# A fused graph block: attention scores of two batches in one go, a new order of the loop, whole o and y in the last six batches

## What was changed

Scores are made for both batches of a pair in one stretch of 32 matmuls, the even batch in the left half of each score bank and the odd batch in the right half. VectorE's mask of the odd batch waits for the exponentials of the even one, since both are in one bank. The loop makes one pass for a pair: 25 passes for t = 8 to 56, and ahead of and behind it the steps are written out. TensorE's order inside is new; the lists of the other engines are ordered anew as well. For batches 58 to 63, ScalarE copies o and y whole to SBUF in float32, VectorE makes no low part, and the product with the (centred) float32 weights is two float32 matmuls in place of six of split parts.

```diff
+            def o_whole(b):
+                act.wait_ge(pv_done, b + 1)
+                nc.scalar.activation(o_t[:, b % PR], oy_bank[:, 0:D].rearrange("p (c n) -> p c n", c=KC),
+                                     ACT.Copy).then_inc(ot_made, 1)
...
                 dve.wait_ge(s_done[j], b + 1)
+                if b % 2 == 1:
+
+                    dve.wait_ge(exp_done[j], b)
                 for c in range(KC):
-                    s = s_bank[j][:, c * N:c * N + N]
+                    s = s_bank[j][:, D * (b % 2) + N * c:D * (b % 2) + N * c + N]
...
-            def scores_of(b):
+            def scores_of(b, count):
+
                 p = b // 2
-                if b == 0:
-                    pe.wait_ge(first_made, 2)
-                else:
-                    pe.wait_ge(kq_made, 2 * p + 2)
-                for c in range(KC):
-                    for j in (1, 0, 3, 2):
-                        if c == 0 and b >= 1:
+                pe.wait_ge(kq_made, 2 * p + 2)
+                for a, c in itertools.product(range(b, b + count), range(KC)):
+                    for j in (0, 2, 1, 3):
+                        if a == b and c == 0 and b >= 1:
                             pe.wait_ge(exp_done[j], b)
-                        last = nc.tensor.matmul(s_bank[j][:, c * N:c * N + N], q_t[32 * j:32 * j + 32, p % PR, c, b % 2],
-                                                k_t[32 * j:32 * j + 32, p % PR, c, b % 2], start=True, stop=True)
-                        if c == KC - 1:
-                            last.then_inc(s_done[j], 1)
+                        first = D * (a % 2) + N * c
+                        last = nc.tensor.matmul(s_bank[j][:, first:first + N], q_t[32 * j:32 * j + 32, p % PR, c, a % 2],
+                                                k_t[32 * j:32 * j + 32, p % PR, c, a % 2], start=True, stop=True)
+                        if a == b + count - 1 and c == KC - 1:
+                            last.then_inc(s_done[j], count)
 
...
+            def product_whole(dest, rows, weights):
+                for c in range(KC):
+                    last = nc.tensor.matmul(dest, rows[:, c], weights[:, c], start=c == 0, stop=c == KC - 1)
+                return last
+
+            def project_whole(b):
+                pe.wait_ge(ot_made, b - WHOLE_O + 1)
+                product_whole(w_bank[:, 0:D], o_t[:, b % PR], wproj_c).then_inc(proj_done, 1)
+
+            def transform_whole(b):
+                pe.wait_ge(yt_made, b - WHOLE_Y + 1)
+                product_whole(v_bank[:, 0:D], y_t[:, b % PR], wgnn_c).then_inc(w_done, 1)
+
...
-            for t in range(5, B - 3):
-                scores_of(t)
-                if t >= 6:
-                    pe.wait_ge(u_made, t - 5)
-                else:
-                    pe.wait_ge(pt_made[1], t - 2)
-                values_of(t + 2)
-                pe.wait_ge(ot_lo_made, t - 2)
-                aggregate(t - 5)
-                pe.wait_ge(pt_made[0], t - 1)
-                k_or_q(t + 2, 0)
-                pe.wait_ge(v_made, t + 3)
-                transpose_probs(1, v_bank, t - 2)
-                k_or_q(t + 2, 1).then_inc(kq_done, 1)
-                pe.wait_ge(t_made, t - 3)
-                project(t - 3)
-                pe.wait_ge(pt_made[1], t - 1)
-                transform(t - 5)
-                pe.wait_ge(kq_made, t + 3)
-                transpose_probs(0, kq_bank, t - 1)
-                pe.wait_ge(yt_lo_made, t - 4)
-                attend(t - 2)
+            for t in range(8, B - 6, 2):
+                pe.wait_ge(pt_made[0], t - 3)
+                k_or_q(t, 0)
+                pe.wait_ge(ot_lo_made, t - 4)
+                aggregate(t - 7)
+                k_or_q(t, 1).then_inc(kq_done, 1)
+                pe.wait_ge(v_made, t + 1)
+                transpose_probs(1, v_bank, t - 4)
+                pe.wait_ge(t_made, t - 5)
+                project(t - 5)
+                pe.wait_ge(kq_made, t + 1)
+                transpose_probs(0, kq_bank, t - 3)
+                pe.wait_ge(pt_made[1], t - 3)
+                transform(t - 7)
+                pe.wait_ge(yt_lo_made, t - 6)
+                attend(t - 4)
+                pe.wait_ge(pt_made[0], t - 2)
+                k_or_q(t + 1, 0)
+                pe.wait_ge(u_made, t - 6)
+                values_of(t + 1)
+                k_or_q(t + 1, 1).then_inc(kq_done, 1)
+                pe.wait_ge(ot_lo_made, t - 3)
+                aggregate(t - 6)
+                pe.wait_ge(v_made, t + 2)
+                transpose_probs(1, v_bank, t - 3)
+                pe.wait_ge(t_made, t - 4)
+                project(t - 4)
+                pe.wait_ge(kq_made, t + 2)
+                transpose_probs(0, kq_bank, t - 2)
+                pe.wait_ge(pt_made[1], t - 2)
+                transform(t - 6)
+                pe.wait_ge(yt_lo_made, t - 5)
+                attend(t - 3)
+                scores_of(t, 2)
+                pe.wait_ge(u_made, t - 5)
+                values_of(t + 2)
```

More of the change, by code:

```diff
@@ new lines, in _ @@
+            bias_x1(0)
+            tu_power(1)
+            x_t_low(5)
+            o_power(2)
+            normalise_probs(0, 5)
+            normalise_probs(1, 4)
+            for t in range(8, B - 6, 2):
+                bias_x1(t - 7)
+                add_beta(t + 1)
+                normalise_probs(1, t - 3)
+                x_t_high(t // 2 + 2)
+                tu_power(t - 6)
+                o_power(t - 5)
+                normalise_probs(0, t - 2)
+                bias_x1(t - 6)
+                normalise_probs(1, t - 2)
+                tu_power(t - 5)
+                add_beta(t + 2)
@@ L274, in _ @@
[L274 to L278, removed]
+            normalise_probs(1, 55)
+            add_beta(59)
+            x_t_high(31)
+            bias_x1(51)
+            tu_power(52)
+            o_power(53)
+            normalise_probs(0, 56)
+            normalise_probs(1, 56)
+            tu_power(53)
+            o_power(54)
+            add_beta(60)
+            bias_x1(52)
+            add_beta(61)
+            normalise_probs(0, 57)
@@ new lines, in _ @@
+            normalise_probs(1, 57)
+            bias_x1(53)
+            x_t_low(31)
+            o_power(55)
+            tu_power(54)
+            normalise_probs(0, 58)
+            normalise_probs(1, 58)
+            o_power(56)
+            add_beta(62)
+            bias_x1(54)
+            tu_power(55)
+            normalise_probs(0, 59)
+            normalise_probs(1, 59)
+            o_power(57)
+            bias_x1(55)
+            tu_power(56)
+            bias_x1(56)
+            o_power(58)
@@ L419, in _ @@
[L419 to L426, removed]
+            exps(1, 3)
+            o_factor(0)
+            o_high_part(1)
+            evict_values(6)
+            exps(2, 3)
+            exps(0, 3)
+            evict_k_or_q(5)
+            exps(3, 3)
+            evict_probs(1, v_bank, 2)
+            evict_probs(0, kq_bank, 2)
@@ new lines, in _ @@
+            exps(3, 5)
+            evict_k_or_q(7)
+            exps(0, 5)
+            exps(2, 5)
+            o_high_part(3)
+            evict_probs(0, kq_bank, 4)
+            o_factor(2)
+            for t in range(8, B - 6, 2):
+                evict_values(t)
+                exps(0, t - 2)
+                exps(2, t - 2)
+                y_high_part(t - 7)
+                evict_k_or_q(t)
+                evict_probs(1, v_bank, t - 4)
+                exps(1, t - 2)
+                evict_probs(0, kq_bank, t - 3)
+                exps(0, t - 1)
+                o_high_part(t - 4)
+                exps(3, t - 2)
+                o_factor(t - 5)
+                evict_values(t + 1)
+                exps(1, t - 1)
+                evict_k_or_q(t + 1)
+                y_high_part(t - 6)
+                evict_probs(1, v_bank, t - 3)
+                exps(3, t - 1)
+                exps(2, t - 1)
+                normalise_u(t - 8)
+                normalise_u(t - 7)
@@ new lines, in _ @@
+            evict_probs(1, v_bank, 54)
+            evict_k_or_q(58)
+            y_high_part(51)
+            exps(2, 56)
+            evict_probs(0, kq_bank, 55)
+            evict_values(59)
+            exps(0, 56)
+            o_high_part(54)
+            o_factor(53)
+            evict_probs(1, v_bank, 55)
+            exps(1, 57)
+            exps(3, 57)
+            exps(0, 57)
+            evict_k_or_q(59)
+            exps(2, 57)
+            y_high_part(52)
+            evict_probs(0, kq_bank, 56)
@@ new lines, in _ @@
+            evict_values(60)
+            o_factor(54)
+            o_high_part(55)
+            exps(3, 58)
+            exps(0, 58)
+            exps(1, 58)
+            y_high_part(53)
+            evict_k_or_q(60)
+            evict_probs(1, v_bank, 56)
+            exps(2, 58)
+            evict_probs(0, kq_bank, 57)
+            exps(0, 59)
+            o_high_part(56)
+            o_factor(55)
+            evict_values(61)
+            exps(3, 59)
+            exps(2, 59)
```

(289 more changed lines are left out.)

517 lines of the change are left out of this document (242 added, 275 removed).

## The computation

```python
q, k, v = split(x @ w_qkv)                              # 64 batches, 8 heads, 128 x 32
attn = softmax(where(adj == 0, -inf, q @ k.T * 32 ** -0.5))
o = (attn @ v) @ w_proj + b_proj
x1 = layernorm(x + o + layernorm(o) * gamma + beta)     # last axis
y = adj @ x1
out = layernorm(x1 + y @ w_gnn + b_gnn)
```

## Where the time went without the edit

| what | value |
| --- | --- |
| time, median of 3 runs (lowest, highest) | 433.98 us (433.46, 434.24) |
| profiled execution: own time, span | 433.81 us, 432.0 us |
| busy over the span: TensorE, ScalarE, VectorE, GpSimd | 97%, 91%, 91%, 83% |
| chain of work that ended last | TensorE 90%, ScalarE 5%, VectorE 2% |
| 200 to 300 us: TensorE, ScalarE, VectorE, GpSimd busy | 100.00, 95.70, 94.09, 86.97 us |
| weight loads ahead of the scores (64 batches): idle before them, in all | 12.8 us |
| start of the scores in two loop steps that follow each other | 199.66 and 205.97 us |
| 400 to 410, 410 to 420, 420 to 432 us: TensorE busy | 7.81, 6.67, 5.25 us |
| granted TensorE clock, 0 to 420 us and 420 to 432 us | 1.00 and 0.59 |

### Profiler output for the unedited kernel

How to read it: one execution, slowest core, us unless ns; L and a number is a source line. 1 busy time by engine, 2 the same in 40 slices (tenths; PEclk the granted TensorE clock), 3 DMA queues, 4 the chain that set the end, 5 groups by cost and what they waited for, 6 DMA issues and landing times.

```text
span 432.0 us, 14822 instructions
## 1 busy us (share of the span) xinstructions
PE 417.5 (97%) x4760; PEld 381.7 (88%) x4760; DVE 392.8 (91%) x2016; ACT 393.8 (91%) x1544; POOL 357.9 (83%) x461
## 2 busy tenths in 40 slices
PE   9999999999999999999999999999999999999763
PEld 8888999999999999999999999999999999998653
DVE  4789999999999999999999999999999999999993
ACT  4999999999999999999999999999999999998952
POOL 4579888889888888988888898888889888878763
PEclk9999999999999999999999999999999999999995
DMA  8711122122122122212212221221221210100002
GB/s 232 220 50 51 39 74 61 53 75 76 49 63 77 51 63 74 62 53 75 75 53 61 74 69 44 75 75 51 64 75 51 64 50 27 44 20 15 12 27 74
DMA packets 24828, 28.08 MB, mean 65 GB/s; under 512 B 2224, under 2 KB 20656, under 8 KB 24752
## 3 DMA queue, kind: packets, MB, share of 16 engines
q1 hardware_dynamic: 24752, 27.14, 21.3%
HBM read 18.74 MB, written 8.39 MB: 63 GB/s over the span
## 4 chain that ended last, share of the span: by engine, by line
PE 90%; ACT 5%; DVE 2%; POOL 1%; issue 1%; POOLq 0%; DVEq 0%
PE v_bank L827 23%; PE kq_bank L827 19%; PE w_bank L827 10%; PE s_bank L869 9%; PE oy_bank L887 8%; PE oy_bank L903 6%; PE kq_bank L877 6%; PE v_bank L877 6%; ACT probs L324 2%; PE w_bank L820 1%; ACT probs_t L346 1%; POOL probs L181 1%; PE kq_bank L848 1%; ACT o_t_hi L351 0%; DVE u_sb L618 0%
## 5 line engine op out<-in xcount | busy, mean ns | idle before, releaser
L324 ACT ACTIVATE probs<-s_bank,neg_max 128x128 f32<-128x128 f32 x512 | 186.3, 401 | 0.6 <-DVE neg_max L561 0.6
L181 POOL TENSOR_TENSOR probs<-probs,row_inv 128x512 f32<-128x512 f32 x128 | 133.9, 1047 | 3.9 <-DVE row_inv L569 3.8
L561 DVE CUSTOM_DVE_ANT_0 s_bank<-s_bank,block_add 128x128 f32<-128x128 f32 x512 | 134.3, 315 | 1.5 <-PE s_bank L869 1.4
L324 ACT ACTIVATION_READ_ACCUMULATOR probs<-s_bank,neg_max 128x1 f32 x512 | 123.4, 241 | 0.0
L203 POOL TENSOR_TENSOR tu_rstd<-tu_mv,minus_half 128x2 f32<-128x2 f32 x60 | 42.6, 710 | 47.2 <-DVE tu_mv L608 47.1
L561 DVE DVE_READ_ACCUMULATOR2_ANT neg_max<- 128x1 f32 x512 | 72.7, 142 | 0.0
L827 PE MATMUL kq_bank<-xt_hi,wqkv_hi 128*128 128x256 f32 x248 | 59.3, 320 | 0.1
L827 PE MATMUL kq_bank<-xt_hi,wqkv_lo 128*128 128x256 f32 x248 | 49.8, 282 | 0.0
L827 PE MATMUL kq_bank<-xt_lo,wqkv_hi 128*128 128x256 f32 x248 | 49.6, 281 | 0.0
L227 POOL TENSOR_TENSOR x_bias<-x,b_gnn_c 128x256 f32<-128x256 f32 x64 | 47.3, 739 | 1.4 <-DVE x L612 1.3
L235 POOL TENSOR_TENSOR xb<-x_in,beta_b 128x256 f32<-128x256 f32 x64 | 46.9, 734 | 0.6 <-DMA beta_b<-in_L_gnn_ln_beta 0.6
(11 more groups left out here) (92 smaller groups left out, 1208.2 us busy)
## 6 DMA issues: line engine op xcount, KB each, us to landing
xt_in<-in_x_cols SPq DMA_DIRECT2D x32, 256.0 KB, 2.9
x_in<-in_x SPq DMA_DIRECT2D x32, 256.0 KB, 2.9
result<-out_sb SPq DMA_DIRECT2D x64, 128.0 KB, 1.8
wqkv<-in_L_gnn_w_qkv SPq DMA_DIRECT2D x3, 256.0 KB, 4.4
wproj<-in_L_gnn_w_proj SPq DMA_DIRECT2D x1, 256.0 KB, 4.7
wgnn<-in_L_gnn_weight SPq DMA_DIRECT2D x1, 256.0 KB, 7.2
b_proj_b<-in_L_gnn_b_proj SPq DMA_DIRECT2D x1, 128.0 KB, 5.5
beta_b<-in_L_gnn_ln_beta SPq DMA_DIRECT2D x1, 128.0 KB, 5.5
```

The costliest lines, as they stand in the source:

```text
L181: nc.gpsimd.tensor_tensor(p, p, row_inv[:, b % SR, 2 * i:2 * i + 2, :, None].to_broadcast([128, 2, KC, N]), ALU.mult).then_inc(normed[i], 1)
L324: last = nc.scalar.activation(probs[:, b % PR, j, c], s_bank[j][:, c * N:c * N + N], ACT.Exp, bias=neg_max[:, b % SR, j, c:c + 1], scale=- ...
L561: last = nc.vector.tensor_tensor_reduce(out=s, in0=s, in1=block_add[:], scale=-SCALE, scalar=HUGE, op0=ALU.add, op1=ALU.min, accum_out=neg ...
```

## Measured

The edit cost 0.53% of the run time.

| what | before | after |
| --- | --- | --- |
| time, median (lowest to highest, 12 runs each) | 433.49 us (432.18 to 435.58) | 435.6 us (433.75 to 437.19) |
| profiled execution: own time, span | 433.81 us, 432.0 us | 436.21 us, 434.4 us |
| ratio of after to before | | 1.0053, 95% interval 1.0034 to 1.0071 |
| busy over the span: TensorE, ScalarE, VectorE, GpSimd | 97, 91, 91, 83% | 95, 90, 90, 83% |

The account below looks back on a forecast made before the run. TensorE was taken to bound the middle of the kernel. From 434.0 us, 3.5 us for the loop and 1.2 us for the end came off and 0.5 us for the start went on: 429.8 us, 8 times in 10 426.8 to 433.8 us.

Parts of the forecast that it names:

- a microsecond off TensorE's stream is a microsecond off the kernel: Middle of the kernel: TensorE always busy, 6.32 us a batch, so its savings carry over if the other engines keep up.
- The start: Beginning of the kernel: first scores wait for the first values, 0.5 us lost.
- The loop: Steady pairs: fewer turns of the array into scores, net 0.13 us a pair, 3.5 us over some 27 pairs.
- The stand of 0.20 us ahead of the scores: TensorE's wait before score weight loads: paired scores turn 32 times instead of 64, saving 0.20 us a pair.
- the spare exit: After scores: one turn back to full-height products spared, about 0.1 us, paid again where a K product follows attend.
- One more entry into products: TensorE's new loop order enters products from other matmuls once more a pair, a loss of 0.07 us.
- Whole o and y: Last batches: two or three low parts of 0.43 us leave VectorE's chain, products no shorter, 1.2 us gained.
- The rival: Loop: scores come in lumps, ScalarE lacks exponentials, TensorE waits, about 437 us; own chance not given, any slowdown 0.16.

## Afterwards

### Why the prediction was wrong

Forecast were 429.8 us, 8 times in 10 between 426.8 and 433.8 us, and faster with chance 0.74; measured were 435.6 us, against 433.49 us before.

- **The main cause.** One load of x came too late. SyncE's list of transfers, which the change did not touch, has the load of the last pair (batches 62 and 63) behind the store of batch 50's result. ScalarE's new list makes that result behind exponentials of batch 60, so the load went out at 384.3 us (364.7 us before), GpSimd stood 5.5 us for it, and with it a bias that VectorE, TensorE and ScalarE needed in turn. With the load issued one store earlier and nothing else changed, the kernel took 429.29 us, 0.92% faster than before; with the result of batch 50 normalised earlier on ScalarE instead, 428.36 us, 1.18% faster. Either edit takes 6.5 us out of one step.
- **The step that failed** is "a microsecond off TensorE's stream is a microsecond off the kernel, as long as the others, which do the same work in the loop, keep up". It was argued by the busy shares of the four engines in the loop, and its saving was spread over all pairs. In the loop they did keep up: ScalarE was busy 96.4 of 100 us. What didn't was the queue of transfers, which has no busy share, and it failed behind the loop. For the new lists there the sum had no term at all, and they cost 6.9 us: 5.4 us in the step with the late load and 1.5 us in the four steps ahead of it. The whole diff showed the new place of `normalise_u(50)`, ScalarE's last normalisation of batch 50; the order of loads and stores in SyncE's list showed what hangs on it.
- **The start** was put at 0.5 us lost, for first scores that wait for the first values. It lost 2.9 us in the profiled execution. Most of it was again a load: GpSimd's addition of beta for batch 2 was put ahead of the first probabilities and held them until the second load of x had landed; TensorE waited 2.2 us, and its clock fell to 0.83 and 0.74 for 8 us. With that addition moved back as well as the last load freed, the kernel took 426.94 us, 2.35 us less than with the load alone. In the three profiles with the addition moved back, batch 5 reached attend at 53.6 to 54.1 us (53.56 us before the change, 56.47 us after it), so the rest of the new start, with first scores at 10.1 us in place of 8.2 us, cost about 0.5 us at most.
- **The loop** gained as forecast, from fewer turns into scores, but its terms were mis-sized: 0.13 us a pair forecast, 0.22 us measured (12.43 against 12.65 us), 5.3 us over 24 pairs where 3.5 us were forecast for 27. The stand of 0.20 us ahead of the scores was counted as saved; it comes back whole, as 0.20 us ahead of the K product that now follows attend, which the forecast had at 0.1 us. What was gained is inside the scores: a stretch of 32 takes 1.10 us from its first load to the next product, twice one of 16 took 1.32 us, where the forecast had 0.1 us for the spare exit. One more entry into products was put at 0.07 us of loss; in sum the new order of the other products cost nothing. Cutting the 32 scores in two with the values between cost 0.39 us in the stream itself. The Trainium skill, "TensorEngine Tiling (Array Packing)", section "Key Properties", says that changing the tiling mode drains the engine; the trace agrees, by the 0.20 us that weight loads stand ahead of the scores, and ahead of the K product behind attend, with nothing else to wait for.
- **Whole o and y** were right in direction: forecast 1.2 us, measured 2.3 us when done alone (431.04 us, 0.9956 of before). The term counted only low parts that leave the chain, and took the products of the end as equally long at the lowered clock. But the clock didn't fall: 1.00 from 420 to 428 us where it had been 0.77 and 0.50. Executions of both kernels at the full clock to the end differ by 1.0 to 1.4 us; that this equals the forecast is in part luck, as it leaves out that the products are longer there. In the run with whole o and y alone the last product took 1.12 us for 1.64 us, the last aggregate 0.46 us for 0.87 us.
- **The rival** that was named, ScalarE left without exponentials and TensorE waiting for it in the loop, came near in time (437 us) and did not happen: TensorE was busy 100.00 us of 200 to 300 us.
- **Left open.** The four written-out steps between the loop and the lost step lost 1.5 us; with the last load issued earlier they still lose it, and no run takes them apart.

### What to carry to other kernels

When the lists of engines are reordered, read every queue that the diff does not touch too: a list of transfers that mixes loads and stores ties each load to the engine that makes the data of the store ahead of it. An operation that is only due much later (a beta for eight batches on, a result that is merely stored) is harmless late by itself, and costs what stands behind it in its list. And a loop that got faster says nothing of the steps written out at both ends, where the same lists start and run dry; measure the gain stage by stage, as here +2.9 us in the start, -5.3 in the loop, +1.5 in the four steps behind it, +5.4 in the one that waited, +0.2 up to the last attend and -2.4 behind it.

### What the hardware showed that was not expected

Two float32 products of 256 columns in place of six fp32r matmuls made the end faster although each is 0.15 to 0.2 us longer at the full clock (1.15 against 0.96 us): TensorE was busy 3.71 us of the 4 us before 420 us instead of 2.37 us, and the granted clock stayed at 1.00 instead of falling to 0.50. That one caused the other is not shown. No run changed TensorE's busy time alone, three of 15 executions of the kernel before have a mean clock of 0.999 and so no such fall, and in the kernel with the last load of x issued earlier TensorE was busy only 1.92 us of 416 to 420 us and the clock was 1.00 from 420 to 424 us.

The lowered clock cost the kernel before about 1.3 us as far as its 15 executions on one chip tell: 433.4 to 433.9 us at a mean clock of 0.990 or less, 432.1 to 432.2 us at 0.999.
